# Mixed columns normed without a second centring, the eight largest sought in the logits, the second expert layer by small products, and other idle products between these steps

### Which function is being tuned?

```python
# token attention, after the window attention
y   = x - 0.1 * einsum('bnm,bmd->bnd', sim, x)       # x: _ln_t(t), centred over the channels
mu  = mean(y, axis=-1);  var = mean((y - mu) ** 2, axis=-1)
t   = t + (y - mu) / sqrt(var + 1e-6) * ln_weight + ln_bias
...
# experts, on u = _ln_t(t)
logits = einsum('bsd,ed->bse', u, gate_w) + gate_b   # 16 experts
probs  = softmax(logits, axis=1)                     # over the 3136 tokens of an image
topv, topi = top_k(probs over tokens, 8)             # 8 tokens for each expert
pooled = sum over the 8 of u[topi] * topv            # one row of 32 for each expert
h   = gelu([pooled, 1] @ weight1[e])                 # 128
out = [h, 1] @ weight2[e]                            # 32
t   = t + scatter_add(topi, topv * out)
```

### Which lines change?

Four parts. The mixed columns are taken as already centred, since both terms of the sum are centred over the channels: no mean, no subtraction, the variance from the squares alone; the weight is multiplied in ahead of the root. `gates` and `experts` become one function: the short last chunk of tokens goes first, the eight largest are sought in the logits, the largest of a row gives the softmax its offset, the exponential of the 64 candidates is taken apart from that of all logits, and the division by the sum is moved into the pooled rows and the outputs. The second expert layer becomes 16 products of 2 columns, transposed afterwards by VectorE. The idle products stand behind other steps, in other counts.

```diff
-            for i, step, count in ((1, 1, 3), (0, 4, 3), (0, 7, 3), (1, 3, 3), (0, 8, 3), (0, 9, 3), (1, 4, 3), (1, 7, 3), (0, 10, 3), (0, 11, 3),
-                                   (0, 12, 3), (0, 13, 3), (1, 8, 3), (1, 9, 3), (0, 14, 3), (1, 10, 3), (1, 11, 3), (1, 12, 3), (1, 13, 3),
-                                   (0, 17, 3), (1, 14, 3), (1, 16, 2)):
+            for i, step, count in ((1, 1, 3), (0, 2, 3), (0, 4, 2), (0, 5, 3), (1, 2, 3), (1, 4, 1), (0, 6, 3), (0, 7, 3), (1, 5, 3), (0, 8, 3),
+                                   (0, 9, 3), (1, 6, 3), (1, 7, 3), (0, 10, 3), (0, 12, 2), (1, 8, 3), (1, 9, 3), (0, 13, 3), (1, 10, 3), (1, 12, 2)):
                 pe.wait_ge(n_dve[i], step)
                 idle_products(pe, psum[:, 0], ident16, count)
...
-            def mean_mixed(i):
-                dve.wait_ge(n_dve[i], 1)
-                dve.tensor_reduce(total[:, i], un[:, i], AX.X, ALU.add).then_inc(n_dve[i], 1)
-                dve.wait_ge(n_dve[i], 2)
-                dve.tensor_scalar(mean[:, i], total[:, i], 1 / C, None, ALU.mult).then_inc(n_dve[i], 1)
...
             def spread_mixed(i):
                 dve.wait_ge(n_act[i], 1)
                 dve.tensor_reduce(ssq[:, i], sq[:, i], AX.X, ALU.add).then_inc(n_dve[i], 1)
-                dve.wait_ge(n_dve[i], 4)
-                dve.tensor_tensor(mean2[:, i], mean[:, i], mean[:, i], ALU.mult).then_inc(n_dve[i], 1)
-                dve.wait_ge(n_dve[i], 5)
-                dve.scalar_tensor_tensor(var[:, i], ssq[:, i], 1 / C, mean2[:, i], ALU.mult, ALU.subtract).then_inc(n_dve[i], 1)
-                dve.wait_ge(n_dve[i], 6)
-                dve.tensor_scalar(half[:, i], var[:, i], 1e-6, None, ALU.add).then_inc(n_half, 1)
+                dve.wait_ge(n_dve[i], 2)
+                dve.tensor_scalar(half[:, i], ssq[:, i], 1 / C, 1e-6, ALU.mult, ALU.add).then_inc(n_dve[i], 1)
...
-            def normed(i):
-                c = yt[:, i]
-                dve.tensor_tensor(c, un[:, i], spread(mean, i), ALU.subtract).then_inc(n_dve[i], 1)
-                dve.wait_ge(n_dve[i], 8)
-                dve.tensor_tensor(c, c, by_channel(ln_w), ALU.mult).then_inc(n_dve[i], 1)
+            def weighted(i):
+                dve.wait_ge(n_dve[i], 1)
+                dve.tensor_tensor(yt[:, i], un[:, i], by_channel(ln_w), ALU.mult).then_inc(n_dve[i], 1)
...
             add_mix(0)
-            mean_mixed(0)
             turn_mix(1)
             add_mix(1)
             spread_mixed(0)
-            mean_mixed(1)
-            normed(0)
+            weighted(0)
             spread_mixed(1)
             scaled(0)
+            weighted(1)
             second_centre(0)
-            normed(1)
+            scaled(1)
             second_spread(0)
-            scaled(1)
             second_centre(1)
...
+        ORDER = (NCH - 1, *range(NCH - 1))
+        HALF_IN = HT // 4 + 1
+        TURNS = (16, 18, 20, 22)
...
         @block.vector
-            dve.tensor_reduce(peak[:], peaks[:], AX.X, ALU.max).then_inc(v, 1)
-            dve.wait_ge(r_mm, 1)
-            dve.tensor_reduce(low[:], ps_peaks.rearrange("o (q r) -> o r q", q=QUARTERS), AX.X, ALU.max, negate=True).then_inc(v, 1)
...
-            dve.tensor_scalar(gate[:], gate[:], over[:], None, ALU.mult).then_inc(v, 1)
-            for h in range(HALVES):
-                dve.max(best[:, h], gate[:, h]).then_inc(best_in, 1)
...
+            dve.wait_ge(l_ev, HALF_IN)
+            dve.max(best[:, 0], gate[:, 0]).then_inc(best_in, 1)
+            dve.wait_ge(l_ev, NCH)
+            dve.max(best[:, 1], gate[:, 1]).then_inc(best_in, 1)
...
+            dve.max(top[:], flat(cand)).then_inc(top_in, 1)
+            dve.wait_ge(top_in, 1)
+            for q in range(0, QUARTERS, 2):
+                dve.tensor_scalar(npeak[quarter(q)], top[:, 0:1], -1.0, None, ALU.mult).then_inc(npeak_in, 1)
+            dve.wait_ge(e_cand_in, 1)
+            dve.max(e_top[:], flat(e_cand)).then_inc(e_top_in, 1)
+            dve.wait_ge(e_top_in, 1)
+            dve.match_replace(flat(rest), e_top[:], flat(e_cand), 0.0).then_inc(rest_done, 1)
+            dve.wait_ge(rest_done, 1)
+            dve.tensor_tensor(chosen[:], e_cand[:], rest[:], ALU.subtract).then_inc(chosen_done, 1)
+            dve.wait_ge(chosen_done, 1)
+            for q in range(QUARTERS):
+                dve.tensor_copy(taken[quarter(q)], chosen[:, :, q, :]).then_inc(taken_in, 1)
...
+            left(0)
+            picks(0)
+            left(1)
+            tokens_first(0, 1)
+            dve.wait_ge(left_out, 2)
+            dve.tensor_tensor(pick[LASTQ, :, QCOLS:], gate[LASTQ, :, QCOLS:], other[LASTQ, :, QCOLS:], ALU.subtract).then_inc(picked, 1)
+            picks(1)
+            dve.wait_ge(picked, 2)
+            dve.transpose(tail_t[LASTQ].rearrange("p h r -> p (h r)"), pick[LASTQ, :, QCOLS:]).then_inc(turned, 1)
+            tokens_first(1, 3)
+            dve.wait_ge(r_mm, 1)
+            dve.tensor_reduce(total[:], ps_norm, AX.X, ALU.add).then_inc(over_in, 1)
+            dve.wait_ge(over_in, 1)
+            dve.reciprocal(over[:], total[:]).then_inc(over_in, 1)
+            dve.wait_ge(over_in, 2)
+            dve.tensor_scalar(own_over[:], own, over[:], None, ALU.mult).then_inc(over_in, 1)
...
             dve.wait_ge(o_mm, 1)
-            dve.tensor_tensor(o_each[:], ps_o[:], own_expert[:, :, None].broadcast_to([128, E, C]), ALU.mult).then_inc(o_ev, 1)
-            dve.wait_ge(o_ev, 1)
-            dve.tensor_reduce(o_row[:], o_each[:].rearrange("p e c -> p c e"), AX.X, ALU.add).then_inc(o_ev, 1)
+            for q in range(QUARTERS):
+                dve.transpose(o_row[quarter(q)], ps_o[0:C, 0:EG]).then_inc(o_ev, 1)
...
         @block.scalar
-            act.activation(gate[:, :, 0:QCOLS], gate[:, :, 0:QCOLS], ACT.Exp, bias=npeak[:], accum_out=norm[:, 0:1]).then_inc(a, 1)
-            act.activation(gate[LASTQ, :, QCOLS:], gate[LASTQ, :, QCOLS:], ACT.Exp, bias=npeak[LASTQ], accum_out=norm[LASTQ, 1:2]).then_inc(a, 1)
...
+            act.activation(e_cand[:].rearrange("r h q k -> r (h q k)"), cand[:].rearrange("r h q k -> r (h q k)"), ACT.Exp,
+                           bias=npeak[0:EG]).then_inc(e_cand_in, 1)
+            act.wait_ge(const_set, 1)
+            act.activation(gate[LASTQ, :, QCOLS:], gate[LASTQ, :, QCOLS:], ACT.Exp, bias=npeak[LASTQ], accum_out=norm[LASTQ, 2:3]).then_inc(e_done, 1)
+            for h in range(HALVES):
+                act.activation(gate[:, h, 0:QCOLS], gate[:, h, 0:QCOLS], ACT.Exp, bias=npeak[:], accum_out=norm[:, h:h + 1]).then_inc(e_done, 1)
...
         @block.tensor
-            pe.wait_ge(best_in, 2)
-            idle_products(pe, pool_bank[:], ident16, 3)
-            pe.wait_ge(chosen_done, 1)
-            idle_products(pe, pool_bank[:], ident16, 2)
-            for k in (1, 2, 3):
-                pe.wait_ge(picked, k)
-                idle_products(pe, pool_bank[:], ident16, 2)
-            pe.wait_ge(turned, 2)
+            pe.wait_ge(e_cand_in, 1)
+            idle_products(pe, banks[3][:], ident16, 5)
+            pe.wait_ge(e_done, 3)
+            pe.matmul(ps_norm, same_row, norm[:], start=True, stop=True).then_inc(r_mm, 1)
+            idle_products(pe, banks[3][:], ident16, 2)
+            pe.wait_ge(left_out, 1)
+            idle_products(pe, banks[3][:], ident16, 3)
+            pe.wait_ge(picked, 1)
+            idle_products(pe, banks[3][:], ident16, 2)
+            pe.wait_ge(left_out, 2)
+            idle_products(pe, banks[3][:], ident16, 1)
+            pe.wait_ge(turned, 1)
             for t in range(TILES):
                 if t == HT:
+                    idle_products(pe, banks[3][:], ident16, 3)
+                    pe.wait_ge(turned, 2)
+                    idle_products(pe, banks[3][:], ident16, 2)
                     pe.wait_ge(turned, 3)
...
             pe.wait_ge(h_done, 1)
-            pe.matmul(ps_o[:].rearrange("p e c -> p (e c)"), hidden[:].rearrange("p q r -> p (q r)"), w2[:].rearrange("h e c -> h (e c)"),
-                      start=False, stop=True).then_inc(o_mm, 1)
+            for e in range(E):
+                end = pe.matmul(ps_o[0:C, 0:EG].rearrange("c (b e) -> c b e", b=IMAGES)[:, :, e], w2[:, e], hidden[:, :, e], start=False, stop=e == E - 1)
+            end.then_inc(o_mm, 1)
+            idle_products(pe, banks[3][:], ident16, 3)
```

More of the change, by code:

```diff
@@ L226, in _ @@
             for name in late:
-                sp.dma_start(res[name][:], d[name]).then_inc(ld_late, 16)
+                rows = d[name].rearrange("o e c -> (o e) c") if name == "w2_b" else d[name]
+                sp.dma_start(res[name][:], rows).then_inc(ld_late, 16)
             sp.dma_start(centre[:], d["c_centre"]).then_inc(ld_centre, 16)
@@ L958, in token_attention @@
         inv_sd = sb("b_inv_sd", [128, IMAGES * TILES])
-        total, mean, mean2, ssq, var, inv, dev, half = (sb(f"b_tok{i}", [128, IMAGES, TILES]) for i in range(8))
+        total, mean, ssq, inv, dev, half = (sb(f"b_tok{i}", [128, IMAGES, TILES]) for i in range(6))
```

(134 more changed lines are left out.)

63 lines of the change are left out of this document (28 added, 35 removed).

### What does the profiler show before the change?

The page is one execution under the profiler, slowest core; times in us unless marked ns, Lnnn a source line. Parts: engine busy times, 40 slices in busy tenths (PEclk is TensorE's granted clock), DMA queues, the critical chain, the costliest instruction groups (busy, mean ns, idle before and its releaser), DMA issues. The chain is left out here.

```text
span 461.6 us, 8607 instructions; the slowest of 8 cores (457.3 to 461.6 us)
## 1 busy us (share of the span) xinstructions
PE 408.0 (88%) x3484; PEld 180.1 (39%) x3484; DVE 346.8 (75%) x434; ACT 329.3 (71%) x561; POOL 56.4 (12%) x63
## 2 busy tenths in 40 slices
PE   0599999989898989899999999989999999787595
PEld 0377877857521222123333333222333333223453
DVE  2575778783846423555999999999999999998552
ACT  2329769684899989999998889868989895212401
POOL 0675552300370000000000000000000000000000
PEclk9999999999999999999999999999999999999768
DMA  6000000000020000000000000000000000000001
GB/s 183 0 0 4 2 1 1 1 1 0 4 54 0 1 0 4 0 2 2 3 1 3 1 1 1 1 1 1 1 1 1 2 1 1 0 0 2 2 0 72
DMA packets 2034, 4.17 MB, mean 9 GB/s; under 512 B 569, under 2 KB 1129, under 8 KB 1994
## 3 DMA queue, kind: packets, MB, share of 16 engines
q1 hardware_dynamic: 1450, 2.95, 2.1%
q10 hardware_dynamic: 544, 0.66, 0.5%
HBM read 2.13 MB, written 0.84 MB: 6 GB/s over the span
## 5 line engine op out<-in xcount | busy, mean ns | idle before, releaser
L1376 DVE SCALAR_TENSOR_TENSOR b_wid<-b_prob 128x3136 f16<-128x3136 f32 (+1 forms) x50 | 168.2, 3416 | 3.6 <-ACT b_prob L1293 3.6
L1293 ACT ACTIVATE b_prob<-b_psum 128x784 f32<-128x784 f32 (+1 forms) x200 | 152.6, 827 | 22.8 <-PE b_psum L1097 11.7
L1177 PE MATMUL b_psum<-b_prob,b_u_sc 128*32 128x384 f32 (+3 forms) x800 | 86.2, 506 | 1.8 <-ACT b_y_out L1324 1.1
L1097 PE MATMUL b_psum<-right,left 99*128 99x392 f16 (+1 forms) x400 | 85.2, 332 | 1.5 <-ACT b_prob L1293 1.3
L1283 ACT ACTIVATE b_wid<-b_psum 128x1088 f32<-128x1088 f32 (+12 forms) x72 | 73.1, 1027 | 5.9 <-PE b_psum L1106 3.3
L1097 PEld LDWEIGHTS b_psum<-right,left 99*128 99x128 f16 (+1 forms) x400 | 30.4, 98 | 80.9 <-ACT b_prob L1293 65.5
L1106 PE MATMUL b_psum<-right,left 96*128 96x512 f16 (+8 forms) x188 | 45.6, 347 | 11.4 <-ACT b_wid L1283 8.6
L1017 DVE TENSOR_TENSOR b_prob<-b_wid,b_prob 128x1344 f32<-128x1344 f32 (+12 forms) x16 | 17.6, 1118 | 25.7 <-ACT b_wid L1283 25.6
L1654 POOL MEMSET gate<- 96x64 f32 x1 | 0.1, 148 | 288.6 <-POOLq L917 288.6
L1017 DVE TENSOR_TENSOR b_e_sum<-b_wid,b_e_sum 128x1344 f32<-128x1344 f32 (+12 forms) x16 | 19.6, 1240 | 19.2 <-ACT b_wid L1283 19.0
L1144 PE MATMUL b_psum<-b_wid,b_ones 128*32 128x392 f32 (+16 forms) x256 | 33.2, 429 | 0.1
(11 more groups left out here) (314 smaller groups left out, 464.5 us busy)
## 6 DMA issues: line engine op xcount, KB each, us to landing
a_x_cm<-x SPq DMA_DIRECT2D x1, 784.0 KB, 7.0
right<-left SPq DMA_DIRECT2D x3, 196.0 KB, 3.2
w_sb<-w SPq DMA_DIRECT2D x2, 256.0 KB
out<-d_o_all SPq DMA_DIRECT2D x1, 512.0 KB, 2.7
pack<-c_pack ACTq DMA_DIRECT2D x1, 374.0 KB, 9.4
out<-d_o_all SPq DMA_DIRECT2D x1, 288.0 KB, 2.9
b_col_dram<-b_row_sb SPq DMA_DIRECT2D x14, 1.5 KB
pack<-c_pack ACTq DMA_DIRECT2D x1, 131.0 KB, 6.8
```

The lines of the kernel that those rows point to most:

```text
L1097: end = pe.matmul(out[:, a, :], left[i][0:rows, t * 128:t * 128 + m], right[i][0:rows, n0 + a * h:n0 + (a + 1) * h], start=True, stop=True)
L1177: end = pe.matmul(y_banks[q * C:(q + 1) * C, k, 0:w], u_sc[0:m, i, t, :], group_columns(prob[n % P_BUFS][0:m], q, k), start=t == 0, stop=F ...
L1293: act.activation(prob[n % P_BUFS][0:m, c * GR:(c + 1) * GR].rearrange("p (a n) -> p a n", a=2), bank_of(JOB["p", n, c])[0:m, :, 0:CH], ACT ...
L1376: dve.scalar_tensor_tensor(wid[n % W_BUFS][0:m, 0:N], p, PSCALE * C1 / C2, p, ALU.add, ALU.mult, accum_out=w_sum[0:m, n:n + 1]).then_inc(w ...
```

### How long did it take before?

| | us |
|---|---|
| time, median of 3 runs (462.90 to 463.18) | 463.06 |
| the profiled execution: its own time | 463.46 |
| its span on the slowest core (core 6) | 461.6 |
| spans of the 8 cores | 457.3 to 461.6 |
| add of image 0's mixed columns starts | 397.69 |
| last norm ends | 424.12 |
| last logits out | 431.17 |
| last turn of the picks ends | 444.36 |
| pooling products start | 446.91 |
| output products start | 454.68 |

### Faster or slower?

Run time went down by 1.7%.

The changed kernel takes 455.25 us (454.76 to 455.45, 4 runs) against 463.12 us of the kernel before in the same comparison: ratio 0.9826, 95% interval 0.9809 to 0.9843, 7.9 us faster. The forecast was 449.3 us (446.5 to 454.0): the direction held, the time lies above the range.

The account below looks back on a forecast made before the run. The prediction took the kernel from about 398 us on as one serial chain; gains of 4.3 + 5.5 + 2.5 + 0.6 + 1.1 = 14.0 us gave 449.1 us. It predicted 449.3 us, range 446.5 to 454.0.

Parts of the forecast that it names:

- Norm stage: Norm stage on VectorE: dropping each image's mean, two small variance steps and one full subtraction gives net 4.3 us.
- the wait that the removed sum had covered: Norm stage: turning image 1 now waits about 0.7 us for TensorE's last mixing products; 5.0 us becomes net 4.3.
- Gates: From last logits to last turn: new order with the same durations ends about 5.5 us earlier, 0.3 us block boundary included.
- a wait that would go: Before the pooling: seven idle products at half clock delayed ready data; earlier idle products should give back about 2.5 us.
- an overlap: Pooling: half of it overlaps the second turn, gaining 0.6 us.
- Experts: Second expert layer: 32 products of about 0.03 us and four transposes of about 0.2 us replace larger steps, gaining 1.1 us.
- The fallen clock: Gates: if the clock falls there, 18 idle products take 0.43 us each and give back about 4 us: 453 us.

### Why was the prediction right in direction and too large in size?

**The main cause.** The kernel became 7.9 us faster because two stages that are one chain of VectorE steps lost steps: the norm stage went from 26.43 to 21.78 us and the gates, up to the last turn of the picks, from 20.40 to 15.56 us, measured on one core that came to them at the same time in both kernels. Each stage put alone into the kernel before shrank as much (to 21.77 and 15.58 us). That is 9.5 us; 1.8 us were given back, 0.76 before the first output product and 1.04 after it, because TensorE's clock fell to half at the second expert layer. With nine idle products (products on TensorE that nobody reads, 512 columns each) set into the gaps of the expert layers, and nothing else but the time of some turns changed, the clock held on all cores until the outputs were over, and the kernel took 452.3 to 453.3 us instead of 455.25.

**Where the forecast gain went.** Of 14.0 us forecast, the stages of that core show 7.7. The pooling lacks 3.1 us, experts and outputs 2.9, the gates 0.7; the norm stage gave 0.35 more.

**Norm stage, forecast 4.3 us: right.** The removed steps were added up, and the wait that the removed sum had covered was subtracted. Measured 4.65 us; the wait is there, 0.77 us for 0.7 forecast. No run separates the other 0.35 us; the order of the steps changed too. What the forecast did not see is that the time also hangs on what comes behind: this stage alone, on the old gates, brought 2.0 us in the end, because the pooling then waited 1.66 to 2.56 us behind idle products at half clock on all eight cores.

**Gates, forecast 5.5 us: mechanism right, size 0.7 too large.** The forecast kept the durations of the steps and summed them in the new order; it states only the total, so the term that was too small cannot be named for certain. Measured 4.84 us. A part is visible in the order of chunks: with the short chunk first, the copy of the last full chunk starts 5.25 us after the stage's first weight load (422.13 to 427.38, core 5), before it was 4.72 us (424.41 to 429.13, core 6), and the search in the second half waits for that chunk.

**Pooling, forecast 2.5 us for a wait that would go and 0.6 for an overlap: this step failed.** The lines read for it came from the slowest core of the kernel before, where the pooling waited 2.5 us behind idle products at half clock, and that wait was read as the kernel's. In the profiled execution only two of eight cores had it, the two on which the half clock that begins in the gates lasted 13.7 us instead of 6.8; the slowest core without it had a span of 460.9 us, 0.7 us below the slowest of all, so 0.7 us was all that it could give there. The overlap was there already: on that core the pooling began at 446.32 us, before the last turn ended at 446.72. From the last turn's end to the pooling's end it took 0.83 us in both kernels. Taking the last six idle products before the pooling out of the way, with the new norm stage on the old gates, did not make the kernel faster (462.85 us without them, 461.35 with them): the clock then stayed at half through the layers on four cores.

**Experts, forecast a gain of 1.1 us, and nothing lost in the outputs: failed by the clock.** One large product, the product with the mask and the sum were to give way to 32 small products and four transposes, all priced at full clock. Measured: 0.76 us lost before the outputs and 1.04 us after. The sizes at full clock can be read from the kernels in which the clock held: from the second half of the pooling to the first output it took 7.21 us in the changed kernel with the large product put back, and 6.68 with the small ones behind the norm stage of before, so the form itself is worth 0.5 us, half of the forecast. The 32 small products took 1.17 us, no less than the large one's 1.12, and 0.037 us each where 0.03 was forecast. On such products the Trainium skill ("TensorE: Matmul & The Clock Gate", section "Wait — 56ns, not 53.3ns?") says that the distance of two products never falls below about 25 ns however few their columns are; the trace agrees in that two columns (1.17 us for 32, 37 ns each) were no cheaper than the pooling's 64 (0.77 us for 26, 30 ns each).

**The fallen clock, forecast as a side case for the gates (453 us): right kind of event, wrong place.** That 453 lies near the measured 455.25 us is luck. The gates held the clock, with idle products that begin earlier; the layers behind lost it. As made, the small products cost more than they brought: with the large product, mask and sum put back, the kernel took 453.58 us, 1.7 less than the change. The three idle products behind the second layer did not help: left out, the kernel took 454.07 us and the outputs still ran 3.19 us on its slowest core.

**What stays open.** With the norm stage of before ahead of them, the same expert layers kept the full clock on all eight cores (457.85 us, outputs 2.17 us); the clock fell there too, but only 1.1 to 2.3 us after the 48 output records. In the changed kernel it fell 42.0 to 42.8 us after each core's own first add of the mixed columns, though the cores came to that add up to 3.5 us apart; with the norm stage of before it was 52.0 to 53.2 us. Why the stage ahead decides that, whether by when the light stretch begins or by what ran before it, these runs do not tell; a pure delay between the stages was not tried, nor the old norm stage with the new one's idle products.

### What carries over to other kernels?

A change that takes work from TensorE, or makes its products small, has to be priced with the clock that the next steps will then get. Here idle products spread into the light stretch held the clock (452.3 to 453.3 us), and those behind it only queued (leaving them out gave 454.07 us for 455.25). A wait seen on the slowest core is worth what the slowest core without it leaves, so look at the same stage on every core before counting it. Idle products that seem to delay the chain may be what pays for the clock after them, as on four of eight cores here; take them out only together with a look at the stage behind.

### What did the runs show of the hardware?

A TensorE that the profile shows as busy can lose its clock: in the changed kernel it was busy 3.00 of 3.00 us between 440 and 443 us, until 442.30 us with products of 2, 8 and 128 columns, each with a weight load (2.37 us of loads), and the clock fell in that stretch, at about 442.2 us; with the large product in the same place (slowest core, from 441.64 us) it was busy 2.39 of 3.00 us between 442 and 445 us and kept it. The two levels were 1.00 and 0.50 of full speed, that is 2.4 and 1.2 GHz: three idle products of 512 columns took 0.82 us at the one and 1.46 at the other. The Trainium skill names these two levels too ("TensorE: Matmul & The Clock Gate", section "Part 1: The HAM clock gate (the "warmup" mystery)").
